# Cross-attention and ternary feed-forward: the first two head groups interleaved, and queries normalised ahead of the low part of attended values

### Which function is being tuned?

```python
def _layernorm(x, axis=-1, eps=1e-05):
    ...
# x (16, 64, 512), ctx_4096 (16, 64, 512); 32 heads over 8 KV heads of 128 (a KV head with its 4 query heads is one group)
def _L0_xattn_ref(latents, context, Wq, Wk, Wv, Wo, q_norm_w, k_norm_w):
    kv = jnp.concatenate([context, latents], axis=1)
    q = (latents @ Wq).reshape(bsz, q_len, HEADS, HEAD_DIM).transpose(0, 2, 1, 3)
    k = (kv @ Wk).reshape(bsz, kv_len, KV_HEADS, HEAD_DIM).transpose(0, 2, 1, 3)
    v = (kv @ Wv).reshape(bsz, kv_len, KV_HEADS, HEAD_DIM).transpose(0, 2, 1, 3)
    q = rms_norm(q, q_norm_w)
    k = rms_norm(k, k_norm_w)
    qg = q.reshape(bsz, KV_HEADS, groups, q_len, HEAD_DIM)
    scores = jnp.einsum('bhgqd,bhkd->bhgqk', qg, k) * scale
    probs = jax.nn.softmax(scores.astype(jnp.float32), axis=-1).astype(q.dtype)
    out = jnp.einsum('bhgqk,bhkd->bhgqd', probs, v)
    ...
    return out @ Wo
def _L0_ffn_ref(x, w_gate, w_up, w_down):
    gate = jax.nn.silu(_bitlinear(x, w_gate))
    up = _bitlinear(x, w_up)
    return _bitlinear(gate * up, w_down)
x = x + _L0_xattn_ref(_layernorm(x, axis=-1), ctx_4096, ...)
x = x + _L0_ffn_ref(_layernorm(x, axis=-1), ...)
```

### What was edited?

A table ORDER gives the group and tile of each unit: group 0 tiles 0 to 5, then group 1 and group 0 in turn (units 6 to 9), then the rest of group 1, so that the 16 units of both groups are interleaved. Tiles 6 and 7 of context and latents are prepared for units 7 and 9. Group 1's weight scales are now derived in two chains (in units 3 and 6), its pieces are split in units 4, 5, 7 and 8, and the third and last set of context scales moves from unit 3 to unit 4. In all units VectorE calls norm_q ahead of low_ot, and in the opening w_sums ahead of norm_k; before unit 1 the context split and sums of tile 1 and 2 move ahead of norm_k(0). The diff, cut; what is left out swaps n // TILES and n % TILES for ORDER, and waits of one group for those of two:

```diff
+LEAD = 6
+ORDER = [(0, t) for t in range(LEAD)]
+for i in range(TILES - LEAD):
+    ORDER += [(1, i), (0, LEAD + i)]
+ORDER += [(1, t) for t in range(TILES - LEAD, TILES)] + [(g, t) for g in range(2, GROUPS) for t in range(TILES)]
+FIRST = [ORDER.index((g, 0)) for g in range(GROUPS)]
+OPENING = ORDER.index((0, TILES - 1)) + 1
 WK, WQ, WO = KC * HD, KC * HPG * HD, HPG * HID
...
-PARTS0 = ((0, 2), (2, 5), (5, 8))
+PARTS = (((0, 2), (2, 5), (5, 8)), ((0, 5), (5, 8))) + (((0, 8),),) * (GROUPS - 2)
+MATS = (((0, 2), (2, 3), (3, 4)), ((0, 3), (3, 4))) + (((0, 4),),) * (GROUPS - 2)
+CHAINS = [(g, part) for g in range(GROUPS) for part in range(len(PARTS[g]))]
...
 CTX_SETS = ((0, 1), (1, 2), (2, 4), (4, 6), (6, 8))
-CTX_UNITS = (2, 3)
-A_FIRST = TILES
+CTX_UNITS = (2, 4)
+K_EPS = [(0, 0, 1), (0, 1, 2), (0, 2, 4), (0, 4, 6), (1, 0, 6), (0, 6, 8), (1, 6, 8)] + [(g, 0, TILES) for g in range(2, GROUPS)]
+O_INV = [(0, 0, 4), (0, 4, 6), (0, 6, 8)] + [(g, 0, TILES) for g in range(1, GROUPS)]
+A_FIRST = OPENING
 T_FIRST = A_FIRST + TURNS + 2
...
+def tile_at(n):
+    return ORDER[n][1] if n < UNITS and ORDER[n][0] == 0 else None
+def step_of(table, n):
+    g, t = ORDER[n]
+    return next(i for i, (h, a, b) in enumerate(table) if h == g and a <= t < b) + 1
 def stats_in(n):
     g, j = n // TILES + 1, n % TILES
-    if g == GROUPS:
-        return []
     if g == 1:
         return [(0, 5), (0, 6), (0, 7)] if n == 0 else \
-            [(1, i) for i in {1: (0, 1, 2), 2: (3, 4), 3: (5, 6, 7)}.get(j, ())]
-    when = {1: (0, 1, 2), 2: (3, 4, 5), 3: (6, 7)} if g == 2 else {0: (0, 1), 1: (2, 3), 2: (4, 5), 3: (6, 7)}
-    return [(g, i) for i in when.get(j, ())]
+            [(1, i) for i in {1: (0, 1, 2), 2: (3, 4), 4: (5,), 5: (6, 7)}.get(j, ())]
+    return [(g, i) for i in {0: (0, 1), 1: (2, 3), 2: (4, 5), 3: (6, 7)}.get(j, ()) if g < GROUPS]
...
         return [(0, i) for i in ((5, 6), (7,))[n - 2]]
-    if g == 1:
-        return [(1, i) for i in {5: (0, 1), 6: (2, 3), 7: (4,)}.get(j, ())]
-    now = [(g - 1, i) for i in ({0: (5, 6), 1: (7,)} if g == 2 else {0: (6,), 1: (7,)}).get(j, ())]
-    if g < GROUPS:
-        now += [(g, i) for i in {5: (0, 1), 6: (2, 3), 7: (4, 5)}.get(j, ())]
-    return now
+    if n <= TILES:
+        return [(1, i) for i in {4: (0, 1), 5: (2, 3, 4), 7: (5, 6), 8: (7,)}.get(n, ())]
+    now = [(g - 1, i) for i in {0: (6,), 1: (7,)}.get(j, ()) if g > 2]
+    return now + [(g, i) for i in {5: (0, 1), 6: (2, 3), 7: (4, 5)}.get(j, ()) if g < GROUPS]
 def chain_in(n):
     g, j = n // TILES + 1, n % TILES
-    if n == 1:
-        return 0, 2
-    if g < GROUPS and j == 4:
-        return g, 0
-    return None
+    if n < TILES:
+        return {1: (0, 2), 3: (1, 0), 6: (1, 1)}.get(n)
+    return (g, 0) if g < GROUPS and j == 4 else None
 def chain_no(g, part):
-    return part if g == 0 else g + 2
+    return CHAINS.index((g, part))
 def pieces_of(g, part):
-    return PARTS0[part] if g == 0 else (0, NP)
+    return PARTS[g][part]
 def mats(g, part):
-    return ((0, 2), (2, 3), (3, 4))[part] if g == 0 else (0, 4)
+    return MATS[g][part]
...
-            part = next(p for p, (a, b) in enumerate(PARTS0) if a <= i < b) if g == 0 else 0
+            part = next(p for p, (a, b) in enumerate(PARTS[g]) if a <= i < b)
             return chain_no(g, part) + 1
...
-                g, t = n // TILES, n % TILES
-                pool.wait_ge(k_eps_done, len(CTX_SETS) + g if g else ctx_set(t) + 1)
+                g, t = ORDER[n]
+                pool.wait_ge(k_eps_done, step_of(K_EPS, n))
                 pool.wait_ge(k_sq_done, n + 1)
                 pool.tensor_tensor(k_v[:, :], k_ss[:, :], k_eps[:, g % 2, t, :], ALU.add).then_inc(k_sum_done, 1)
                 pool.wait_ge(k_sum_done, n + 1)
                 pool.tensor_tensor(k_r[:, :], k_v[:, :], half[:, 0:2], ALU.pow).then_inc(k_r_done, 1)
             def q_power(n):
-                if n % TILES == 0:
-                    pool.wait_ge(q_eps_done, n // TILES + 1)
+                g = ORDER[n][0]
+                if n == FIRST[g]:
+                    pool.wait_ge(q_eps_done, g + 1)
                 pool.wait_ge(q_sq_done, n + 1)
-                pool.tensor_tensor(q_v[:, :], q_ss[:, :], q_eps[:, n // TILES % 2, :], ALU.add).then_inc(q_sum_done, 1)
+                pool.tensor_tensor(q_v[:, :], q_ss[:, :], q_eps[:, g % 2, :], ALU.add).then_inc(q_sum_done, 1)
                 pool.wait_ge(q_sum_done, n + 1)
...
             c_rows(1)
-            lat_stats(2)
+            split_ctx(1)
+            c_sums(2)
             dve.wait_ge(nw_done, 1)
             norm_k(0)
             low_v(0)
-            split_ctx(1)
+            lat_stats(2)
             dve.wait_ge(row_sq_done, 2)
             k_epsilons(0, 1, 2)
-            c_sums(2)
             norm_lat(2)
...
                 w_epsilons(g, part)
-                if g:
-                    q_epsilons(g)
-                    k_epsilons(g, 0, TILES)
-                    o_scales(g, 0, TILES)
-                else:
+                if g == 0:
                     for c in range(3):
                         c_least(c)
                     dve.wait_ge(m_inv_done, 3)
                     o_scales(0, 0, 4)
-            for n in range(1, TILES):
+                if g and part == 0:
+                    q_epsilons(g)
+                    k_epsilons(g, 0, 6 if g == 1 else TILES)
+                if g and part == len(PARTS[g]) - 1:
+                    o_scales(g, 0, TILES)
+            for n in range(1, OPENING):
+                norm_q(n - 1)
                 if n >= 4:
                     low_ot(n - 4)
-                norm_q(n - 1)
                 if n >= 2:
                     row_max(n - 2)
-                norm_k(n)
                 if n in CTX_UNITS:
                     c_sums(CTX_UNITS.index(n) + 3)
                 if chain_in(n):
                     w_sums(*chain_in(n))
+                norm_k(n)
                 low_v(n)
-                if n + 1 < TILES:
-                    split_ctx(n + 1)
-                if n + 2 < TILES:
-                    norm_lat(n + 2)
+                if tile_at(n + 1) is not None:
+                    split_ctx(tile_at(n + 1))
+                if tile_at(n + 2) is not None:
+                    norm_lat(tile_at(n + 2))
                 if n >= 2:
...
                     c_norms(CTX_UNITS.index(n) + 3)
-                if n + 3 < TILES:
-                    lat_stats(n + 3)
+                if tile_at(n + 3) is not None:
+                    lat_stats(tile_at(n + 3))
                 if n in CTX_UNITS:
...
                     k_epsilons(0, a, b)
+                    if a == 6:
+                        k_epsilons(1, a, b)
                     c_least(c)
                     dve.wait_ge(m_inv_done, c + 1)
                     o_scales(0, a, b)
                 if chain_in(n):
                     scales_of(*chain_in(n))
                 if n >= 4:
-                    dve.wait_ge(o_inv_done, 1)
                     add_out(n - 4)
-            for n in range(TILES, UNITS):
+            for n in range(OPENING, UNITS):
                 chain = chain_in(n)
-                low_ot(n - 4)
                 if chain:
                     w_sums(*chain)
                 norm_q(n - 1)
+                low_ot(n - 4)
                 for g, i in splits_in(n):
...
             for n in range(UNITS):
-                g, t = n // TILES, n % TILES
-                if t == 0:
+                g, t = ORDER[n]
+                if n == FIRST[g]:
                     pe.wait_ge(w_lo_done, g * NP + 2)
-                if n < TILES:
-                    pe.wait_ge(lat_in[n % 2], 16 * (n // 2 + 1))
-                    pe.wait_ge(ctx_lo_done, n + 1)
+                if g == 0:
+                    pe.wait_ge(lat_in[t % 2], 16 * (t // 2 + 1))
+                    pe.wait_ge(ctx_lo_done, t + 1)
                 kv_rows(n)
                 if n == 0:
                     c_stat(1)
                 if n >= 2:
                     scores(n - 2)
-                if n >= TILES and chain_in(n):
+                if n >= OPENING and chain_in(n):
                     w_stat(*chain_in(n))
-                if t == 0 and g:
+                if g and n == FIRST[g]:
                     pe.wait_ge(w_lo_done, g * NP + 5)
                 queries(n)
                 if n == 0:
                     c_stat(2)
                 if n in CTX_UNITS:
                     c_stat(CTX_UNITS.index(n) + 3)
-                if n < TILES and chain_in(n):
+                if n < OPENING and chain_in(n):
                     w_stat(*chain_in(n))
```

More of the change, by code:

```diff
@@ L188, in build @@
         w_s = sb("w_s", [P, 4], F32)
-        w_si = sb("w_si", [P, 4], F32)
-        w_se = sb("w_se", [P, 4], F32)
+        w_si = sb("w_si", [P, 2, 4], F32)
+        w_se = sb("w_se", [P, 2, 4], F32)
         lat_sq = sb("lat_sq", [P, HPG], F32)
@@ L421, in _ @@
                             load_w(g + 1, i)
```

(51 more changed lines are left out.)

### What did one profiled run look like?

How to read it: one execution, slowest core, us unless ns; L and a number is a source line. 1 busy time by engine, 2 the same in 40 slices (tenths; PEclk the granted TensorE clock), 3 DMA queues, 4 the chain that set the end, 5 groups by cost and what they waited for, 6 DMA issues and landing times.

```text
span 707.5 us, 15157 instructions
## 1 busy us (share of the span) xinstructions
PE 675.9 (96%) x4843; PEld 439.2 (62%) x4843; DVE 587.1 (83%) x1352; ACT 498.0 (70%) x1868; POOL 398.1 (56%) x528
## 2 busy tenths in 40 slices
PE   7787899999999999999999999999999999989996
PEld 6464566666666666666666566666666666546663
DVE  5788898688868887798789987998799877778984
ACT  5686578677876788577766786678667645576883
POOL 1667666566665765576556666566666656630100
PEclk9999999999999999999999999999999999999998
DMA  8598379856975688567755886488754543430101
GB/s 270 132 207 153 74 161 173 143 107 156 186 140 111 141 196 155 108 139 156 155 116 115 181 166 121 103 180 175 136 104 106 96 83 67 76 61 1 44 31 45
DMA packets 200286, 89.73 MB, mean 127 GB/s; under 512 B 182672, under 2 KB 182800, under 8 KB 200208
## 3 DMA queue, kind: packets, MB, share of 16 engines
q1 hardware_dynamic: 200208, 88.78, 60.4%
HBM read 42.60 MB, written 2.10 MB: 63 GB/s over the span
## 4 chain that ended last, share of the span: by engine, by line
PE 62%; DVE 21%; POOL 6%; issue 5%; ACT 3%; DMA 2%; SPq 0%; DVEq 0%; POOLq 0%; ACTq 0%
PE b_o L1349 6%; PE b_o L1351 6%; PE b_o L1350 6%; PE b_q L1349 5%; PE b_q L1351 5%; PE b_q L1350 5%; PE b_kv L1349 5%; PE b_kv L1350 5%; PE b_kv L1351 5%; DVE ws L835 4%; PE b_o L1528 2%; DVE qn L942 2%; PE b_up L1495 2%; DVE prob L985 2%; DVE acc L996 2%
## 5 line engine op out<-in xcount | busy, mean ns | idle before, releaser
L642 ACT ACTIVATE prob<-b_s,s_neg,wstat 128x128 f32<-128x128 f32 x256 | 113.8, 454 | 88.7 <-DVE s_neg L953 88.6
L1349 PE MATMUL b_kv<-ws,kvt 128*128 128x256 f16 x512 | 141.2, 276 | 0.7 <-DMA kvt<-xs 0.7
L1350 PE MATMUL b_kv<-ws,kvt 128*128 128x256 f16 x512 | 141.1, 276 | 0.0
L1351 PE MATMUL b_kv<-ws,kvt 128*128 128x256 f16 x512 | 141.0, 275 | 0.0
L529 POOL TENSOR_TENSOR qs<-qn,qs 128x512 f16<-128x512 f32 x64 | 86.0, 1344 | 66.9 <-DVE qs L947 65.8
L1349 PE MATMUL b_q<-ws,kvt 128*128 128x512 f16 x256 | 97.2, 380 | 10.7 <-DVE qn L942 10.1
L1349 PE MATMUL b_o<-ws,ot 128*128 128x512 f16 x256 | 97.0, 379 | 0.2 <-DVE ot L978 0.2
L1350 PE MATMUL b_o<-ws,ot 128*128 128x512 f16 x256 | 97.0, 379 | 0.0
L1351 PE MATMUL b_o<-ws,ot 128*128 128x512 f16 x256 | 97.0, 379 | 0.0
L1351 PE MATMUL b_q<-ws,kvt 128*128 128x512 f16 x256 | 97.0, 379 | 0.0
L1350 PE MATMUL b_q<-ws,kvt 128*128 128x512 f16 x256 | 97.0, 379 | 0.0
(11 more groups left out here) (173 smaller groups left out, 1764.7 us busy)
## 6 DMA issues: line engine op xcount, KB each, us to landing
f_raw<-w_ffn SPq DMA_DIRECT2D x48, 352.0 KB, 3.5
w_raw<-w_attn SPq DMA_DIRECT2D x32, 336.0 KB, 3.8
w_raw<-w_attn SPq DMA_DIRECT2D x16, 352.0 KB, 3.7
w_raw<-w_attn SPq DMA_DIRECT2D x16, 256.0 KB, 3.2
acc<-x SPq DMA_DIRECT2D x8, 256.0 KB, 3.4
ctx_raw<-ctx_t SPq DMA_DIRECT2D x8, 256.0 KB, 4.3
qt<-qs SPq DMA_TRANSPOSE x128, 2.7
y<-res SPq DMA_DIRECT2D x8, 256.0 KB, 2.0
```

Of the source, the lines that this page charges most:

```text
L642: e = act.activation(prob[:, i, :], b_s[:, i * P:(i + 1) * P], ACT.Exp, bias=s_neg[:, i:i + 1], scale=s_scale, accum_out=p_sum[:, i:i + 1])
L1349: pe.matmul(dst, hi, rhi, start=first, stop=False)
L1350: pe.matmul(dst, hi, rlo, start=False, stop=False)
L1351: return pe.matmul(dst, lo, rhi, start=False, stop=last)
```

### What were the times without the change?

| what | value |
|---|---|
| time, median of 3 runs | 707.84 us (707.08 to 709.35) |
| profiled execution: time, span | 709.31 us, 707.5 us |
| busy, share of the span | PE 96%, DVE 83%, ACT 70%, POOL 56% |
| mean granted TensorE clock | 0.995 of full speed |

### Faster or slower?

The edit saved 0.71% of the run time.

| kernel | median us | ratio to the kernel before, 95% interval |
|---|---|---|
| before | 708.09 (706.35 to 709.35) | |
| changed | 702.58 (702.16 to 703.73) | 0.9929 [0.9917, 0.994] |

The change is 5.5 us faster, where 3.0 us were forecast. The profiled execution took 702.16 us (span 700.4 us) after 709.31 us (707.5 us).

The account below looks back on a forecast made before the run. The prediction took VectorE as the limit in units 4 to 7 and TensorE from about 96 us. Its terms, -0.3 - 1.8 - 0.9 = -3.0 us, led from 707.84 to 704.8 us, between 701.5 and 708.0.

Parts of the forecast that it names:

- Step 1: Whole kernel: TensorE limits from about 96 us; before that, in units 4 to 7, VectorE does, busy 17.43 of 20 us.
- Step 2: Saturated part: TensorE's waits for queries, 1.8 us in total, each shorter than 0.60 us, should all go: -1.8 us.
- the head start: Queries normalised ahead of the low part of attended values release TensorE 0.60 us sooner.
- Step 3: Last units' similar wait for queries, together with the small start reordering: -0.9 us, an estimate.
- Step 4: Opening: VectorE's units 3 to 6 at +1.1, -1.8, +1.25, -0.2, and -0.6 for unit 7's query: -0.3 us.
- Step 5: Opening: the interleave by itself buys about nothing, taking only two of eight tiles out and pulling weights forward.
- The way to the other side: Opening: late GpSimd query chain and three group-one splits in a unit lose 3 us, about 710 us; chance of slower 0.11.

### Why was the prediction right in direction and short in size?

**The cause of the measured 5.5 us.** The main one is VectorE's order of two calls in the units where TensorE is full. With that swap alone (queries normalised ahead of the low part of attended values, units 8 to 63) the kernel went from 707.51 to 703.56 us, ratio 0.9949 [0.9932, 0.9965]. All the rest of the change without the swap took 707.89 us, ratio 1.001 [0.9999, 1.0021]: nothing. The rest, about 1.5 us, lies in the opening and is the same swap there: from unit 3 to unit 9 the traces took 66.07 to 67.00 us with the old opening, 64.72 us when only the swap was added to it, 64.75 us in the changed kernel, and 66.60 us in the changed kernel without the swap in its opening. The times bear this part out less firmly: 0.9949 with the swap in the later units alone and 0.9929 [0.9917, 0.994] with the whole change have intervals that overlap.

**Step 1, which engine limits where: right.** TensorE was said to be full from about 96 us on and VectorE to be the limit in units 4 to 7. After the change VectorE is still busy 17.8 to 18.0 of 20 us there, and TensorE still waits 4.8 us for queries between 56 and 100 us (5.7 before).

**Step 2, the waits for queries where TensorE is full, put at -1.8 us: right in place and in direction, too small in size.** The waits did go, but the stretch from unit 9 to unit 63 shrank by 2.92 us (497.17 to 494.25). The prediction took the idle column as the loss. A matmul of 512 columns is drawn 0.38 us long while its successors start every 0.22 us, so each wait in the list hides the 0.16 us by which the drawn end runs past the next possible start:

```profile
399.21 0.38 PE L1349 MATMUL b_q<-ws,kvt 128*128 128x512 f16 x1 [0.33 <-DVE qn L942]
399.43 0.38 PE L1350 MATMUL b_q<-ws,kvt 128*128 128x512 f16 x1
```

This wait reads 0.33 us, and the unit was 9.62 us long in place of 9.12, so it cost 0.50 us. Six waits with 1.8 us of idle time made six units 2.8 us too long (1.8 + 6 x 0.16 = 2.8). The Trainium skill says in "Perfetto Trace Analysis", section "Tensor Engine Instruction (MATMUL, LD_WEIGHTS)", that the end of a TensorE instruction is estimated by the profiler and not observed; the rows here agree, 0.38 us drawn and 0.22 us apart.

**Why the waits went in the changed kernel: mostly the head start, as forecast.** VectorE's round (from one normalisation of queries to the next) in a unit with two weight splits did not get shorter. It took 9.55 us before, without idle time and more than TensorE's 9.12:

```profile
453.40 0.68 DVE L942 TENSOR_TENSOR qn<-b_q,q_r 128x512 f32<-128x512 f32 x1
454.12 0.43 DVE L947 CAST qs<-qn 128x512 f16<-128x512 f32 x1
454.46 2.67 DVE L835 SCALAR_TENSOR_TENSOR ws<-w_raw,w_s,ws 128x704 f16<-128x704 f32 x2
...
462.95 0.68 DVE L942 TENSOR_TENSOR qn<-b_q,q_r 128x512 f32<-128x512 f32 x1
```

In the changed kernel it takes 9.58 us, of which VectorE waits 0.24 us for GpSimd:

```profile
449.98 0.69 DVE L962 TENSOR_TENSOR qn<-b_q,q_r 128x512 f32<-128x512 f32 x1 [0.24 <-POOL q_r L539]
450.70 0.66 DVE L967 CAST qs<-qn 128x512 f16<-128x512 f32 x1
451.28 0.68 DVE L998 SCALAR_TENSOR_TENSOR ot<-b_ot,ot 128x512 f16<-128x512 f32 x1
451.88 2.29 DVE L855 SCALAR_TENSOR_TENSOR ws<-w_raw,w_s,ws 128x704 f16<-128x704 f32 x2
...
459.56 0.69 DVE L962 TENSOR_TENSOR qn<-b_q,q_r 128x512 f32<-128x512 f32 x1 [0.24 <-POOL q_r L539]
```

What differs is how early the round is against TensorE. Before, in the unit ahead of such a pair, TensorE's queries started 0.11 us after the normalisation that frees them had ended; in the changed kernel the normalisation is 0.76 us ahead:

```profile
444.22 0.68 DVE L942 TENSOR_TENSOR qn<-b_q,q_r 128x512 f32<-128x512 f32 x1
445.01 0.38 PE L1349 MATMUL b_q<-ws,kvt 128*128 128x512 f16 x1
...
441.01 0.67 DVE L962 TENSOR_TENSOR qn<-b_q,q_r 128x512 f32<-128x512 f32 x1
442.44 0.38 PE L1371 MATMUL b_q<-ws,kvt 128*128 128x512 f16 x1
```

With the swap in units 8 to 63 as the only edit this lead is 0.76 us too, so it comes from the swap. In the next three units the lead is 0.90, 0.44 and 0.15 us; no wait is listed, and only the last unit is a little long, 9.27 us. The reason given in the prediction, that each wait is shorter than the 0.60 us of head start, is too weak: two units in a row are late by 0.43 + 0.50 = 0.93 us together, more than 0.60. The waits went with little to spare, and with the help of a second effect.

**The second effect was not in the prediction at all.** Before, the weight splits followed right on the queries' cast and ran beside GpSimd's subtraction of the same queries. The splits of 672 columns took 1.45 us there, the subtraction 1.37 us on average; with the low part in between they took 1.23 and 1.16 us, and with only the splits moved away (behind the row maxima) 0.91 and 1.16 us. In the changed kernel part of this is paid back: the queries' cast, 0.43 us before, takes 0.66 us there beside GpSimd's subtraction of the probabilities, and VectorE has its wait of 0.24 us. Over the three rounds around a pair of long units (444.22 to 472.50 us before, 441.01 to 469.13 us after) VectorE took 28.28 us before and 28.12 us after. So of the roughly 0.8 us that such a pair gained, an estimate from these rows is 0.65 us (0.76 less 0.11) for the head start and 0.16 us for the shorter rounds.

Ending the overlap was enough by itself. With only the splits moved away from the subtraction, and the queries as late as before in VectorE's order, its rounds there were 8.9 to 9.1 us, no unit was long, and the kernel took 705.26 us against 708.17. The head start with the overlap kept was no gain: with queries first, splits next and the low part last, the subtraction stayed at 1.38 us, VectorE's rounds grew to 9.95 us, TensorE waited for the low part (3.9 us in six units) and the kernel took 710.42 us. So in the changed kernel the shorter splits are what keeps the new order's rounds at 9.58 us, and the head start is what lets TensorE live with them. What the head start would bring with the splits unchanged and no other loss is not shown by any run.

**Step 3, the last unit and the start, put together at -0.9 us: right in size, for one of its two parts.** Unit 63's queries start 1.06 us sooner, its wait of 0.9 us and the hidden 0.16 us. The wait stayed when only the splits were moved, and went with the swap alone, so this one is the head start. The reordering ahead of unit 1 shows no gain: unit 3 starts at 44.85 us in both traces.

**Step 4, the opening, put at -0.3 us by a sum over VectorE's units 3 to 6 and its head start at unit 7: too small; about -1.5 us in the traces.** Unit 9 starts 1.46 us earlier, and from unit 3 to unit 9 the changed kernel takes 64.75 us where the old opening took 66.07 to 67.00 us. The mechanism named for the low part is right: it fills the gap before the keys. From the normalisation of queries to the keys it is 3.40 us before (75.35 to 78.75 us) and after (72.60 to 76.00 us), now with the low part inside. The terms of units 3 and 5 were mis-sized. From one query normalisation or low part to the next, unit 3 was put at +1.1 us and came out at -0.3 us (12.29 to 12.03 us). The scale chain of group one was priced at 2.05 us, from rows in which one instruction (the queries' epsilons, q_eps) took 1.05 us; where the chain is now, it takes 0.29 us and the chain 1.07 us. Unit 4 was put at -1.8 us and measured -1.9 (12.67 to 10.80); unit 5 +1.25 against +0.5, unit 6 -0.2 against +0.3. In the four traces with the old opening these distances agree within 0.02 us, except for unit 4, which took 12.67 to 13.22 us. The head start of 0.6 us at unit 7 comes on top, so that the queries' normalisation there is 1.96 us earlier (95.36 to 93.40 us) where 0.3 were forecast.

**Step 5, "the interleave by itself buys about nothing": right for interleave and early weight pieces together.** Interleave, early weights and start reordering together, without the swap, measured 1.001, and left the distance from unit 3 to unit 9 at 66.60 us. With the swap in both loops, the kernel without any of them had 0.9946 [0.9926, 0.9965] and the changed kernel 0.9929 [0.9917, 0.994]: the intervals overlap. But with the early weights in place, giving up the interleave cost about 3.9 us (ratios 0.9984 and 0.9929), more than the 1.4 us of VectorE's work that one context split and one normalisation of latents make. The loss is in the opening: from unit 3 to unit 9 its shortest execution took 68.17 us in place of 64.75. Which part of it is waiting and which the clock is not shown. TensorE waited 7.2 us for queries between 56 and 100 us in place of 4.8, though the longest wait was 2.9 us in both. The times of that kernel also go with the clock: 703.9 to 706.1 us at a mean clock of 0.99 or more and 707.6 to 708.9 us at 0.984 or 0.985, where the changed kernel's runs lie within 1.6 us of each other, at 0.993 to 0.999. What the swap does in the opening is about 2 us by the times too (ratios 0.9958 and 0.9929), but not clear of their intervals.

**The way to the other side** (GpSimd's query chain late, three splits in one unit, about 710 us) did not come. GpSimd's chain is what VectorE now waits for, but by 0.24 us and while TensorE has work. A late tile is what brought such times: with all tiles ahead of group one and the last rows loaded late, VectorE waited 2.27 us and the median was 709.46 us.

### What carries over to other kernels?

Where an engine's list of work barely fits the limiting engine's period, look at what runs on the other engines beside each of its long instructions: here the order of calls in VectorE's loop was worth more (3.6 to 4.0 us by the swap, 2.9 us by moving the splits alone) than moving work between stages. Measure what a wait costs by the distance of the same instruction in successive units, and not by the idle column, and add up the lateness of units that follow each other before comparing it with a head start. Compare a stage between two traces only after looking at how much it varies between traces of the same code. Judge an interleave together with the work that it makes early: with early weight pieces and no interleave the ratio was 0.9984, with both 0.9929, with neither 0.9946, and the last two can't be told apart.

### What did the runs show of the hardware?

Instructions of VectorE and GpSimd slowed each other. A VectorE scalar_tensor_tensor with two SBUF tensors (672 columns float32 and fp16) took 0.91 us clear of GpSimd's subtraction, 1.45 us on average in the order that put it beside; GpSimd's subtraction of 512 columns took 1.16 us clear, and up to 1.80 us beside two splits that had started first:

```profile
454.62 1.80 POOL L529 TENSOR_TENSOR qs<-qn,qs 128x512 f16<-128x512 f32 x1 [0.40 <-DVE qs L947]
```

In the changed kernel the subtraction starts 0.44 us before the splits. It is then not slowed, though the first split runs beside it for 0.7 us, and the two splits take 2.29 us in place of 2.67:

```profile
451.44 1.16 POOL L549 TENSOR_TENSOR qs<-qn,qs 128x512 f16<-128x512 f32 x1 [0.36 <-DVE qs L967]
```

A cast of 512 columns from float32 to fp16, with one SBUF input, was slowed too: 0.43 us clear, 0.66 us where it ran beside GpSimd's subtraction of the probabilities. The instructions that read PSUM were not: the low part of attended values took 0.69 us on average before and 0.68 us in its new place, where GpSimd's subtraction runs beside it for 0.5 us in every unit. The Trainium skill names this in "GPSIMD Engine Reference", section "1. Specifications": the SBUF interfaces are shared with VectorE, with contention when a VectorE instruction has two SBUF inputs. The split is such an instruction, and the trace agrees with 0.91 against 1.45 us.

TensorE's clock fell to half (granted 0.50, the 1.2 GHz level) in the opening after or during waits, and not each time. In the kernel before it fell at 55 us after a wait of 1.55 us and did not fall after one of 2.27 us at 63 us; with both swaps in the kernel before it did not fall between 20 and 120 us, with waits of up to 3.13 us. One execution of the kernel without the interleave has four such stretches of about 4 us up to 95 us; others of the same kernel gave a mean clock of 0.992 and were some 5 us shorter. Where it fell, three matmuls of 512 columns took 1.26 us in place of 0.65.
